# A two-layer conditioned transformer: new load order and instruction lists, zero matmuls, and second-layer work moved to GpSimd

## What was changed

The five lists are new, with the same steps but for those named here. Zero matmuls (`idle.p.n`: n of them, 256 columns wide, on the other half of the array) are interleaved with scores that stood alone. In the list of SyncE the gate weights and those of layer 0 come later, and the 1 MB of layer 1 (attn1) behind the stacks of batch 1. For items 4 to 7, four steps leave VectorE for GpSimd: both centrings, the sum of the turned halves, and the middle and low parts. The bias of v is no longer added to v: since the rows of the softmax sum to one, it is folded, multiplied by wo, into the output bias (a matmul and an addition, once), and ScalarE copies v out of its bank.

```diff
-ORDER tensor: warm.4 rows warm.8 mods turn1.0 warm.5 gates0 qk.0 gates1 warm.5 v.0 warm.3 turn1.1 turn1.2 warm.2 qk.1 v.1
-        warm.4 qk.2 v.2 scores.0.0+scores.0.1 scores.0.2 warm.1 scores.0.3 scores.0.4 scores.0.5 scores.0.6 scores.0.7
-        scores.0.8 scores.0.9 scores.0.10 scores.0.11 scores.1.0 scores.1.1 scores.1.2 max_turn0.0 turn1.3 scores.1.3
...
-        scores_t.7.13 turn2.5 scores_t.7.14 proj.6 scores_t.7.15 gate0.5 pv.7.5 pv.7.6 pv.7.7 up0.5 gate1.5
-        out_turn0.7 out_turn1.7 turn2.6 on_turn.7 up1.5 proj.7 gate0.6 down.5 up0.6 gate1.6 turn2.7 up1.6 gate0.7
-        up0.7 gate1.7 up1.7 down.6 down.7
+        warm.4 rows warm.10 mods turn1.0 warm.6 gates0 qk.0 warm.3 v.0 turn1.1 gates1 qk.1 warm.3 v.1 warm.1 turn1.2
+        turn1.3 warm.1 qk.2 v.2 scores.0.0+scores.0.1 scores.0.2+idle.1.3 warm.1 scores.0.3+idle.0.3
+        scores.0.4+idle.1.3 scores.0.5+idle.0.3 scores.0.6+idle.1.4 scores.0.7+idle.0.4 scores.0.8+idle.1.3
+        scores.0.9+idle.0.3 scores.0.10+idle.1.3 scores.0.11+idle.0.3 scores.1.0+idle.1.4 max_turn0.0 qk.3 times
+        scores.1.1+idle.0.4 scores.1.2+idle.1.3 max_turn1.0 v.3 scores.1.3+idle.0.3 bias scores_t.0.0+scores_t.0.1
...
+        scores.7.7 scores.7.8 scores.7.9 up1.4 pv.6.4 scores.7.10+scores.7.11 scores.7.12 max_turn0.7 gate0.5
+        scores_t.6.12+scores.7.13 scores.7.14+scores_t.6.13 down.4 up0.5 gate1.5 scores_t.6.14+scores.7.15 up1.5
+        pv.6.5 pv.6.6 scores_t.6.15 max_turn1.7 down.5 scores_t.7.0+scores_t.7.1 pv.6.7 scores_t.7.2 scores_t.7.3
...
+        turn2.6 scores_t.7.14 scores_t.7.15 pv.7.6 gate0.6 pv.7.7 up0.6 gate1.6 out_turn0.7 out_turn1.7 up1.6
+        on_turn.7 proj.7 down.6 turn2.7 gate0.7 up0.7 gate1.7 up1.7 down.7
-ORDER sync: rows ident x.0 mods early x.1 gates bf edges.0 wide layer0 x.2 x.3 edges.1 stack0.0 stack1.0 stack2.0 stack0.1
-        attn1 stack1.1 stack2.1 stack0.2 mlp1 place_max0.0 place_max1.0 stack1.2 stack2.2 stack0.3 place_max0.1
+        rows ident x.0 mods early x.1 bf edges.0 gates wide x.2 x.3 layer0 edges.1 stack0.0 stack1.0 stack2.0 stack0.1
+        stack1.1 stack2.1 attn1 stack0.2 mlp1 place_max0.0 stack1.2 place_max1.0 stack2.2 stack0.3 stack1.3
...
-WIDE = ["gate of attention", "gate of MLP", "L0_cond_bproj", "L0_cond_b2", "L1_cond_bv", "L1_cond_bo"]
+WIDE = ["gate of attention", "gate of MLP", "L0_cond_bproj", "L0_cond_b2", "L1_cond_bo"]
...
+            def bias():                                  # TensorE
+                bank = take_bank("bias", 0)
+                pe.wait_ge(loaded["attn1"], 16)
+                pe.wait_ge(bv_ready, 1)
+                mm(bank[:, 0:D], bv_wide[:], w_o).then_inc(bank_filled, 1)
...
+            def idle(p, times):
+                r = slice(64 * p, 64 * p + 64)
+                for _ in range(times):
+                    mm(t_bank[p][:, 0:T], zeros[r, 0:P], zeros[r, 0:T])
+                    yield
...
             def copy_v(i):                               # ScalarE
                 b = i % B
+                if i >= B:
+                    act.wait_ge(pv_done, pv_number(i - B, 3, 1) + 1)
                 filled(act, "v", i)
...
+            def bias():                                  # VectorE
+                filled(dve, "bias", 0)
+                dve.wait_ge(wide_loaded, 16)
+                dve.tensor_tensor(bias_row[:], bank_of("bias", 0)[:, 0:D], bo_row, ALU.add).then_inc(bias_ready, 1)
...
-            def add_bv(i):                               # VectorE
-                dve.wait_ge(pv_done, pv_number(i - B, 3, 1) + 1)
-                filled(dve, "v", i)
-                ins = dve.tensor_tensor(v_sb[...], bank_of("v", i)[...], bv_row[...], ALU.add)
-                ins.then_inc(v_ready, 1)
...
+            def centre(w, i):                            # GpSimd, items 4 to 7
+                layer, b = divmod(i, B)
+                x = xs[2 * layer + w]
+                if i >= 2:
+                    filled(pool, f"turn{w + 1}", i - 2)
+                pool.wait_ge(rstd_ready[w], i + 1)
+                for j in range(NT):
+                    pool.tensor_scalar(xn[w][:, i % 2, j, :], x[:, b * NT + j, :], rstd[:, w, i % 2, j:j + 1], None,
+                                       ALU.mult).then_inc(xn_ready[w], 1)
+
+            def split(step, i):
+                middle, low = (parts[:, i % 2, n:n + 4:3, :] for n in (1, 2))
+                pool.wait_ge(rest_ready, i + 1)
+                if step == "middle":
+                    pool.tensor_copy(middle, rest[:]).then_inc(middle_ready, 1)
+                else:
+                    pool.wait_ge(middle_ready, i + 1)
+                    pool.tensor_tensor(low, rest[:], middle, ALU.subtract).then_inc(low_ready, 1)
+
+            def add_turned(i):
+                pool.wait_ge(rot_ready, 2 * (i - B + 1))
+                if i > B:
+                    pool.wait_ge(rest_ready, i)
+                pool.tensor_tensor(qk_full[:], rot_a[:], rot_b[:], ALU.add).then_inc(full_ready, 1)
```

More of the change, by code:

```diff
@@ L59 @@
         ("L1_cond_t1_b2", 2), ("L1_cond_t2_b2", 2), ("turned bq", 1), ("turned bk", 1),
-        ("rotated bq", 1), ("rotated bk", 1)]
+        ("rotated bq", 1), ("rotated bk", 1), ("L1_cond_bv", 1)]
 NROWS = sum(n for _, n in ROWS)
@@ L147 @@
-        out_turn0.7 out_turn1.7 turn2.6 on_turn.7 up1.5 proj.7 gate0.6 down.5 up0.6 gate1.6 turn2.7 up1.6 gate0.7
-        up0.7 gate1.7 up1.7 down.6 down.7""",
-    "vector": """
[L150 to L166, removed]
-        split.7 maxima.6.6 middle.7 maxima.6.7 low.7 maxima.6.8 maxima.6.9 maxima.6.10 maxima.6.11 maxima.6.12
-        maxima.6.13 maxima.6.14 maxima.6.15 add_attention.4 stats2.4 maxima.7.0 maxima.7.1 maxima.7.2 maxima.7.3
-        maxima.7.4 maxima.7.5 maxima.7.6 maxima.7.7 normalise0.5 maxima.7.8 maxima.7.9 maxima.7.10 maxima.7.11
-        maxima.7.12 maxima.7.13 maxima.7.14 maxima.7.15 centre2.4 normalise1.5 times_up0.4 normalise0.6 normalise1.6
-        times_up1.4 add_mlp.4 add_attention.5 stats2.5 centre2.5 add_attention.6 stats2.6 centre2.6 times_up0.5
-        normalise0.7 normalise1.7 times_up1.5 add_attention.7 stats2.7 centre2.7 add_mlp.5 times_up0.6 times_up1.6
-        times_up0.7 times_up1.7 add_mlp.6 add_mlp.7""",
@@ L205 @@
-    "sync": """
-        rows ident x.0 mods early x.1 gates bf edges.0 wide layer0 x.2 x.3 edges.1 stack0.0 stack1.0 stack2.0 stack0.1
-        attn1 stack1.1 stack2.1 stack0.2 mlp1 place_max0.0 place_max1.0 stack1.2 stack2.2 stack0.3 place_max0.1
-        stack1.3 stack2.3 place_max1.1 place_max0.2 place_max1.2 place_max0.3 place_max1.3 stack0.4 stack1.4 stack2.4
-        place_max0.4 stack0.5 stack1.5 stack2.5 place_max1.4 stack0.6 stack1.6 stack2.6 place_max0.5 place_max1.5
-        stack0.7 stack1.7 stack2.7 place_max0.6 place_max1.6 place_max0.7 place_max1.7 store.4 store.5 store.6 store.7""",
+        warm.4 rows warm.10 mods turn1.0 warm.6 gates0 qk.0 warm.3 v.0 turn1.1 gates1 qk.1 warm.3 v.1 warm.1 turn1.2
@@ new lines @@
+        turn1.3 warm.1 qk.2 v.2 scores.0.0+scores.0.1 scores.0.2+idle.1.3 warm.1 scores.0.3+idle.0.3
+        scores.0.4+idle.1.3 scores.0.5+idle.0.3 scores.0.6+idle.1.4 scores.0.7+idle.0.4 scores.0.8+idle.1.3
+        scores.0.9+idle.0.3 scores.0.10+idle.1.3 scores.0.11+idle.0.3 scores.1.0+idle.1.4 max_turn0.0 qk.3 times
+        scores.1.1+idle.0.4 scores.1.2+idle.1.3 max_turn1.0 v.3 scores.1.3+idle.0.3 bias scores_t.0.0+scores_t.0.1
+        scores.1.4+scores.1.5 scores.1.6 scores_t.0.2 scores_t.0.3 scores.1.7 pv.0.0 scores_t.0.4+scores_t.0.5
@@ new lines @@
+        scores.1.8+scores.1.9 times2 max_turn0.1 scores_t.0.6 scores.1.10+scores_t.0.7 scores.1.11 scores.2.0
+        scores_t.0.8+scores_t.0.9 pv.0.1 pv.0.2 pv.0.3 scores_t.0.10+scores.2.1 scores.2.2+scores_t.0.11 pv.0.4
+        max_turn1.1 scores.2.3+scores_t.1.0 scores_t.1.1+scores.2.4 scores.2.5 pv.0.5 pv.0.6 pv.0.7
+        scores_t.1.2+scores_t.1.3 scores.2.6+scores.2.7 scores.2.8 out_turn0.0 out_turn1.0 scores_t.1.4+scores_t.1.5
+        pv.1.0 max_turn0.2 scores.2.9+scores_t.1.6 on_turn.0 scores_t.1.7+scores.2.10 scores.2.11+scores_t.1.8 pv.1.1
@@ new lines @@
+        proj.0 scores.3.0+scores.3.1 scores.3.2+scores_t.1.9 pv.1.2 pv.1.3 max_turn1.2 scores_t.1.10+scores_t.1.11
+        scores.3.3 pv.1.4 turn2.0 scores.3.4 scores.3.5+scores_t.2.0 scores_t.2.1+scores.3.6 hidden0.0 hidden1.0
+        scores_t.2.2+scores_t.2.3 pv.1.5 pv.1.6 pv.1.7 scores.3.7 scores.3.8+scores.3.9 down.0 out_turn0.1
+        scores.3.10+scores.3.11 out_turn1.1 pv.2.0 scores_t.2.4+scores_t.2.5 max_turn0.3 on_turn.1 scores_t.2.6
+        turn1.4 proj.1 scores_t.2.7 scores_t.2.8 qk.4 qk_rot.4 scores_t.2.9 scores_t.2.10 max_turn1.3 pv.2.1 pv.2.2
@@ new lines @@
+        turn2.1 pv.2.3 v.4 scores_t.2.11 hidden0.1 pv.2.4 scores_t.3.0+scores_t.3.1 hidden1.1 pv.2.5 pv.2.6 pv.2.7
+        down.1 out_turn0.2 scores_t.3.2 out_turn1.2 scores_t.3.3 pv.3.0 scores_t.3.4 scores.4.0+scores.4.1
```

(83 more changed lines are left out.)

72 lines of the change are left out of this document (26 added, 46 removed).

## The computation

```python
# layer 0: B=4, T=256, D=128
sh_a, sc_a, gt_a, sh_m, sc_m, gt_m = split(silu(cond) @ Wada + bada, 6)
x = x + gt_a * attention(layernorm(x)*g1+be1 modulated by sc_a, sh_a)   # causal, @ Wproj + bproj
x = x + gt_m * (gelu(xm @ W1 + b1) @ W2 + b2)
# layer 1
nx = ada_rmsnorm(x, cond, ...)               # x * rsqrt(mean(x*x) + eps) * weight * (1+scale) + shift
q, k, v = nx @ wq + bq, nx @ wk + bk, nx @ wv + bv
q, k = rotary(q), rotary(k)
probs = softmax(q k^T / sqrt(8))
x = x + (probs v) @ wo + bo
nx = ada_rmsnorm(x, cond, ...)
x = x + (gelu(nx @ w_gate) * (nx @ w_up)) @ w_down
```

## Baseline

| | before |
|---|---|
| median of 3 runs | 207.23 us (206.68 to 211.2) |
| the profiled execution's own time | 206.82 us |
| its span | 204.8 us |
| TensorE busy | 183.6 us (90%) |
| VectorE busy | 146.2 us (71%) |
| ScalarE busy | 119.3 us (58%) |
| GpSimd busy | 67.2 us (33%) |
| mean granted TensorE clock | 0.967 |

### Profiler output for the unedited kernel

How to read it: one execution, slowest core, us unless ns; L and a number is a source line. 1 busy time by engine, 2 the same in 40 slices (tenths; PEclk the granted TensorE clock), 3 DMA queues, 4 the chain that set the end, 5 groups by cost and what they waited for, 6 DMA issues and landing times.

```text
span 204.8 us, 4642 instructions
## 1 busy us (share of the span) xinstructions
PE 183.6 (90%) x1667; PEld 109.9 (54%) x1669; DVE 146.2 (71%) x364; ACT 119.3 (58%) x220; POOL 67.2 (33%) x153
## 2 busy tenths in 40 slices
...
DMA packets 18899, 13.28 MB, mean 65 GB/s; under 512 B 1375, under 2 KB 18173, under 8 KB 18685
## 3 DMA queue, kind: packets, MB, share of 16 engines
...
...
## 4 chain that ended last, share of the span: by engine, by line
PE 48%; DVE 17%; ACT 9%; DMA 8%; SPq 8%; issue 6%; POOL 3%; ACTq 0%; DVEq 0%; POOLq 0%
PE bank L506 35%; PE bank L660 8%; DVE row_max L1054 5%; DMA x<-in_x 4%; SPq L444 4%; DMA stacks<-parts 4%; ACT probs L817 3%; SPq L416 3%; PE bank L670 3%; DVE bn L973 2%; PE bank L551 1%; DVE xn L996 1%; ACT L817 1%; ACT L841 1%; ACT gelu L850 1%
## 5 line engine op out<-in xcount | busy, mean ns | idle before, releaser
L1054 DVE TENSOR_REDUCE row_max<-bank 128x2 f32<-128x512 f32 (+1 forms) x112 | 70.7, 683 | 7.7 <-PE bank L506 7.6
L817 ACT ACTIVATE probs<-bank 128x512 f32<-128x512 f32 x112 | 61.4, 596 | 17.4 <-PE bank L506 16.7
L506 PE MATMUL bank<-stacks 64*128 64x256 bf16 (+1 forms) x512 | 54.6, 263 | 5.4 <-DMA stacks<-parts 2.3
L506 PEld LDWEIGHTS bank<-stacks 64*128 64x128 bf16 x512 | 23.2, 95 | 34.8 <-issue 9.8
L660 PE MATMUL bank<-probs,v_sb 128*9 128x256 f32 (+1 forms) x512 | 33.5, 354 | 0.6 <-POOL probs L1221 0.5
L1221 POOL TENSOR_SCALAR_AFFINE_SELECT probs<-probs 128x256 f32<-128x256 f32 (+1 forms) x48 | 22.5, 486 | 17.9 <-ACT probs L817 17.1
L1179 POOL TENSOR_TENSOR rstd<-var_eps,minus_half 128x2 f32<-128x2 f32 x16 | 11.4, 711 | 33.3 <-DVE var_eps L981 19.2
L1210 POOL CAST max_parts<-row_max 128x16 bf16<-128x16 f32 x16 | 4.8, 299 | 48.5 <-DVE row_max L1054 48.5
L506 PE MATMUL bank<-xmt,pack_mlp 128*128 128x256 f32 x64 | 16.7, 395 | 0.8 <-DVE hidden L1084 0.3
L824 ACT ACTIVATE o_t<-bank 128x512 f32<-128x512 f32 x16 | 9.6, 599 | 11.8 <-PE bank L660 10.2
L660 PEld LDWEIGHTS bank<-probs,v_sb 128*9 128x9 f32 x512 | 9.5, 89 | 12.2 <-issue 6.4
...
## 6 DMA issues: line engine op xcount, KB each, us to landing
...
stacks<-max_rows SPq DMA_DIRECT2D x32, 6.0 KB
...
```

Source lines behind the costliest of these rows:

```text
L506: return pe.matmul(o, lhs, rhs, start=start, stop=stop)
L817: act.activation(dst, src, ACT.Exp, scale=SCALE).then_inc(exp_done, 1)
L1054: dve.tensor_reduce(row_max[:, i % 2, s0 // MS, qb, p, s0 % MS:s0 % MS + heads], s_bank[number % S_BANKS][:].rearrange("q (s k) -> q s k", ...
```

## A guess before measuring

Mid-span TensorE was taken as tightest, VectorE close behind, with TensorE slack at both ends. Gains of 3 + 1 + 2 + 2.5 - 0.5 = 8 us gave a forecast of 199 us, range 194 to 204.5.

## Measured

Change in run time: -3.0%.

The changed kernel took 201.12 us (median of 4 runs, 199.9 to 203.29) against 206.99 us before: 0.970 of it, 95% interval 0.961 to 0.980, so faster by about 3%, or 6 us. The profiled execution took 202.04 us; its span is 200.2 us. Two other executions took 199.9 and 200.19 us, at a mean granted clock of 0.99 against 0.983 in the profiled one. Every ratio here is to runs of the kernel before on the same chip; a comparison leaves out runs that were disturbed, so that a ratio need not be the quotient of two medians.

A forecast was written before the change was run, and what follows sets the result against it.

The forecast's parts named there:

- clock 3: From 31 to 50 us, granted clock 0.73: zero matmuls where TensorE waits for VectorE's maxima return about 3 us.
- loads 1: The 1 MB layer-1 load goes behind the stacks of batch 1, for which TensorE waited 1.7 us: another 1 us.
- VectorE's relief 2: Layer 1, four items: steps leaving VectorE free some 12 us; TensorE has 3.1 us idle from 100 to 150 us, so 2 us.
- tail 2.5: After 165 us: gates of items 4 and 5 go under the last scores; of 5.7 us idle, 2.5 us saved.
- GpSimd 0.5 off: Rotation to stack gets 1 to 2 us longer an item on GpSimd, mostly covered by other work: 0.5 us off the gain.
- the strongest way against the change: GpSimd's chain, queued behind masks, delays stacks of items 4 to 7 by 3 us each, ending near 212 us; no separate chance.

## Afterwards

### Why the time came out as predicted and the sum did not

The main cause of the 6 us is the start. With the new load order and the zero matmuls alone the kernel before took 198.7 us, 0.951 of its time, and the whole change 0.970. By the profiled executions the changed kernel is 6.4 us ahead when the first exponential of item 1 (batch 1 in layer 0) starts, at 46.4 us, and 4.6 us at the end. The prediction had 4 us for the start (clock 3, loads 1) and 4 for the rest (VectorE's relief 2, tail 2.5, GpSimd 0.5 off); these two traces have 6.4 and a loss of 1.8. The predicted 199 us was 2 us from the measured 201.1, but two steps of the sum were wrong, the loads too small and the tail in sign, and their errors cancelled in part. That the time came so close is luck in this respect.

**The clock, 3 us predicted: right.** With the new loads in the old lists (those of the kernel before), adding the zeros brought item 0's first exponential 2.8 us forward (37.23 to 34.45 us). Taken out of the changed kernel, they cost 4.1 us at item 1's, and the granted clock of 31 to 50 us fell from 1.00 to 0.66, though in a longer execution. What the prediction did not say is the condition: with the old loads in the old lists the zeros alone brought 1.4 us there and no measurable time, because TensorE stood 1.9 us waiting for the stacks of batch 1, and the clock fell behind that. With the new loads besides, this wait is gone and the clock is whole.

**The loads, 1 us predicted: too small.** "The stacks another 1 us" counted one wait of TensorE. In the old lists the new load order alone takes 0.965 of before (201.94 us; 0.977 against the two shortest of the runs of before beside it), and item 1's exponentials start 5.8 us earlier. The larger part lies ahead of the stretch that the prediction looked at: VectorE stood 2.5 us for the bias rows and 2.55 us for the x of batch 2, and its fixed list held the split of item 0 behind them. The x of batch 2 was queued behind 576 KB that are needed later. The bias rows have the same loads ahead of them in both orders; with two x instead of the 576 KB issued right behind them, VectorE still waited 1.6 us for them, but their step came 1.0 us earlier. Why is not shown. These waits were in the trace of before; the sum began at 31 us and missed them. In the new lists the load order is worth less, 1.3 us at item 1's first exponential when undone, probably since the new list of VectorE takes the split of item 0 ahead of those statistics. The two would then mend in part the same wait, each in its way; this is read from the lists, as VectorE's new early list was not undone by itself.

**VectorE's relief, 2 us, less 0.5 for GpSimd: the mechanism holds, inside the new lists.** VectorE's busy time from 100 to 150 us fell from 48.2 to 40.2 us, and TensorE's idle time there from 3.1 to 0.8 us: the 2 us are seen. GpSimd's price is small: TensorE waits at most 1.7 us for one of its steps, and 0.2 us in all for stacks after 55 us. Putting the steps back on VectorE cost 3% (208.45 us). But the move pays only beside lists made for it, and there it mostly pays back what these lists cost without it: from item 1's first exponential to the end the old lists take 149.7 us, the new ones 158.0 with the steps on VectorE and 151.6 with them on GpSimd. In the old lists the move made the kernel 5.5% slower (220.27 us). The prediction named GpSimd's order as the strongest way against the change, with the chain to the stacks queued behind masks. What the trace shows as TensorE's longest wait is the other way round: masks stood 3.1 us behind a sum that waited for VectorE's rotation, and TensorE 4.3 us for a mask.

**The tail, 2.5 us: wrong in sign.** The step was that with items 4 and 5 done earlier less is left behind the last scores. Less was left, but the idle time that was to shrink by 2.5 us grew. From item 1's first exponential to the end, TensorE is busy 140.8 us in 149.7 before and 141.5 us in 151.6 after, so its idle time went from 8.9 to 10.1 us: up to the last exponential it fell from 7.3 to 4.7, and behind that it grew by more. In the stretch behind the last exponential (first before, then after, stretches of the two kernels):

```profile
180.00:202.50 22.50, 20.93 (x136) 15.93 (x134) 9.43 (x28) 6.77 (x11) 1.38 (x2) 1.00 0.05 13
```

```profile
176.90:198.00 21.10, 15.71 (x86) 11.54 (x84) 6.19 (x17) 5.13 (x9) 1.91 (x3) 0.92 0.02 7
```

5.2 us of work left the tail, and it became 1.4 us shorter: the idle time in it grew from 1.6 to 5.4 us. Item 7's chain has few other matmuls to hide behind (timeline of the changed kernel, the wait ahead of a step in brackets):

```profile
184.25 0.42 DVE L1094 TENSOR_TENSOR x<-bank,x_bias 128x256 f32<-128x256 f32 x1 [0.86 <-PE bank L512]
...
186.02 0.72 POOL L1201 TENSOR_TENSOR rstd<-var_eps,minus_half 128x2 f32<-128x2 f32 x1 [11.18 <-DVE var_eps L1013]
...
186.91 1.19 POOL L1211 TENSOR_SCALAR xn<-x,rstd 128x128 f32<-128x128 f32 x2 [0.17 <-POOL rstd L1201]
187.66 0.30 PE L563 MATMUL bank<-pack_ident,xn 128*128 128x128 f32 x1 [1.66 <-POOL xn L1211]
...
189.28 5.31 PE L512 MATMUL bank<-xmt,pack_mlp 128*128 128x256 f32 x16 [0.81 <-ACT xmt L795]
```

Addition, statistics, root, centring (1.19 us on GpSimd, where two centrings took VectorE 0.48 us before), turn and scaling follow one another, and TensorE stands. The clock falls as well, and the sixteen gate and up matmuls take 5.3 us. This fall is not part of every execution: with the old loads put back into the changed kernel, the same tail ran at a whole clock, the sixteen took 3.9 us and the tail 19.7 (stretch of that kernel):

```profile
178.88:198.54 19.66, 14.30 (x86) 10.48 (x84) 6.20 (x17) 5.11 (x8) 1.91 (x3) 1.00 0.03 8
```

TensorE's idle time in the tail is 5.4 us there too, so the clock adds 1.4 us and the idle time is there without it. Work of items 5 and 6 used to fill this time. That it is what hid the chain is read from the traces; the tail's list was not put back by itself.

**What the rest costs.** With loads and zeros alone VectorE's first row maxima start at 21.63 us, with the whole change at 24.99. In the new lists the wide zero matmuls between item 0's first turn and the first scores are 14 where there were 19, the last turn of layer 0 stands ahead of those scores instead of behind, TensorE waits 3.0 us between 10 and 26 us, and the clock falls there (0.91 from 8 to 26 us, where loads and zeros alone have 1.00). This is read from the traces; the early lists were not undone by themselves, and neither was the folded bias. So the 1 to 2% by which the change stays behind its own loads and zeros is measured, and its division among early lists, tail and bias is not.

The Trainium skill (GPSIMD Engine Reference, section Elementwise — side-by-side cycle accounting) has a two-input float32 addition over 2048 elements on GpSimd at 1.96 times VectorE's time. The trace comes near it over 512 elements: the sum of the turned halves took 1278 ns there and 683 ns on VectorE, 1.87 times. The Trainium skill (GPSIMD Engine Reference, section Engine selection) has operations with one input at roughly line rate on GpSimd; at these sizes the measurement decides otherwise, 606 ns against 312 for a centring of 128 columns and 607 against 445 for a cast of 512.
